# Edge stage of a two-layer graph network: the node product issued ahead of the edge product

## The chip, the cores and the metric

The kernel runs on one core of one Trainium2 chip. The metric is the device time of one execution in microseconds (us). The profile is of one further execution of the same program.

## The reference

The input is a graph of 3125 nodes with 256 features each and 50000 edges, given as source and target indices sorted by one end, with 16 features for each edge. Two layers are computed, each behind a layer norm with relu and each added to its input.

The first layer is the one that matters here. For every edge it takes the normalised features of its two end nodes and the edge's own features, and computes

```
h        = relu([node_i, node_j, edge] @ mW1 + mb1)      # 50000 x 512
messages = h @ mW2 + mb2
aggregated = segment_sum(messages, i)                    # 3125 x 256
updated  = relu([node, aggregated] @ uW1 + ub1) @ uW2 + ub2
```

The second layer applies three graph convolutions of 256 channels over the same edges, with a gelu between them.

## The kernel before

Four stages follow each other on the one core. The first (`sort_and_embed`) sorts the edges by source node into tiles of 128 edges and computes two tables of node products, A (kept in SBUF) and B (written to DRAM), so that the first matrix product of the messages is a sum of looked-up rows. The second (`edge_mlp`) is the one that is changed. The third (`build_and_update`) builds the matrix of edge counts and finishes the first layer, and the fourth (`graph_layers`) does the convolutions.

`edge_mlp` works through 440 edge tiles in 220 pairs (`PAIRS`). A pair p goes through these steps, each on its engine:

- SyncE loads the rows of the sorted list (L962), and GpSimd fetches the 512 values of B for each edge with an indirect DMA into one of eight buffers `brow` (L976), a buffer being free once DVE has added the pair that used it.
- DVE makes the one-hot matrices `oh` of two pairs at a time (`one_hots`, L1073).
- TensorE turns them, and the edge features (`turn(p)`, L999 and L1002), into `pTurn`; ScalarE copies them to SBUF as `turned` and `turned_e` (L1048, L1050).
- TensorE makes the edge product `edge(p)` (L1012, L1014): for each of the two tiles one bf16 product of the edge features and two products that pick the rows of A. The result stands in `pEdge`, of which there are two.
- DVE adds the B rows: `add_target(p)`, L1086, gives `pre`.
- ScalarE applies relu to the first tile (`hid_whole`, L1056) and to the second (`hid_upper`, L1060); DVE makes the remainder of the second tile, `hid_lower` (`lower_part(p)`, L1094).
- TensorE makes the node product `node(p)` (L1023, L1025, L1027): the hidden values of the 256 edges summed by node into `pNode`, of which there are two.
- DVE adds `pNode` to the running sums: `add_pair(p)`, L1104. Each raises the semaphore `sums_ready` by one; it stands at one before the first.

Each engine has its own program, and its order is written out by hand. Every loop counts steps i, and an engine works on different pairs in one step:

- TensorE (L1031 and on): `turn(i)`, `edge(i - 1)`, `node(i - 3)`; after every eighth step it loads the table offsets of the next eight pairs into registers (`blocks_of`).
- DVE (L1110 and on): in every second step `one_hots`, then `add_target(i - 1)`, `lower_part(i - 2)`, `add_pair(i - 4)`; every eighth `add_pair` loads registers first.
- ScalarE: the copies of pair i, then the two relus of pair i - 2.

The waits that the change touches are those of `node(p)`. It may overwrite `pNode[p % 2]` only when `add_pair(p - 2)` has read it, which is the first wait below; then it waits for the three hidden parts.

```
def node(p):
    if p >= 2:
        pe.wait_ge(sums_ready, p)
    pe.wait_ge(whole_ready, p + 1)
```

`edge(p)` waits for `turn_copied` of pair p and for `pre` of pair p - 2. `add_target(p)` waits for `edge(p)` and for its B rows, `lower_part(p)` for `hid_upper`, and `add_pair(p)` for `node(p)`. `turn(p)` waits for the one-hots, and for the copies of pair p - 2.

Of the kernel before, what the change touches and what calls it, by code (L numbers as in the profile page):

```python
# [40 lines left out]
PAIRS = E // (2 * P) + NW  # L41
# [29 lines left out]
def blocks_of(nc, eng, table, first, n):  # L71

    _, got = nc.values_load_multi_w_load_instructions(
        table[0:1, first:first + n], engines=[eng.engine], min_val=0, max_val=(NW - 1) * 2 * HID,
        skip_runtime_bounds_check_because="the map counts at most NW - 1 source blocks before a pair of tiles")
    return {first + k: w for k, w in enumerate(got)}
# [830 lines left out]
def edge_mlp(nc, io, dr, keep):  # L907


    with ExitStack() as stack:  # L910
# [45 lines left out]
        @block.sync  # L956
        def _(sp):
            for m in range(QUADS):
                if m >= LCS:
                    sp.wait_ge(pre_ready, 2 * (m - LCS + 1))  # L960
                    sp.wait_ge(cols_copied, m - LCS + 1)
                sp.dma_start(rows[:, m % LCS, :, :], dr.src_list[:, m * LC:(m + 1) * LC, :]  # L962
                             ).then_inc(rows_in[m % LCS], 16)
                if m == LCS:
                    sp.dma_start(ub2[:, :], io["L0_gnn_ub2"].partition_broadcast(P)).then_inc(ub_in, 16)
# [22 lines left out]
        @block.tensor  # L988
        def _(pe):
            mm = nc.tensor.matmul  # L990
            at = blocks_of(nc, pe, keep.pair_at, 0, GRP)

            def turn(p):
                q, j = divmod(2 * p, LC)
                pe.wait_ge(oh_ready, q + 1)
                if p >= 2:
                    pe.wait_ge(turn_copied, p - 1)
                for n in range(2):
                    nc.tensor.transpose(pT[p % 2][:, n * P:(n + 1) * P], oh_upper[:, q % OHQ, j + n, :, 1],  # L999
                                        keep.ident16[:, :])  # L1000
                for n in range(2):
                    last = nc.tensor.transpose(pT[p % 2][0:EW, (2 + n) * P:(3 + n) * P],  # L1002
                                               rows16[:, q % LCS, j + n, 4:4 + EW], keep.ident16[:, :])
                last.then_inc(turn_done, 1)

            def edge(p):
                pe.wait_ge(turn_copied, p + 1)
                if p >= 2:
                    pe.wait_ge(pre_ready, p - 1)
                for n in range(2):  # L1010
                    to = pE[p % 2][:, n * HID:(n + 1) * HID]
                    mm(to, turned_e[:, p % 2, n * P:(n + 1) * P], keep.we[:, :], start=True, stop=False)  # L1012
                    for k in range(2):
                        last = mm(to, turned[:, p % 2, n * P:(n + 1) * P],  # L1014
                                  keep.A[:, 2 * HID + k * HID:][:, bass.ds(at[p], HID)], start=False, stop=(k == 1))
                last.then_inc(edge_done, 1)

            def node(p):
                q, j = divmod(2 * p, LC)
# [3 lines that stand above are left out]
                mm(pN[p % 2][:, :], oh[:, q % OHQ, j, :].bitcast(F32), whole[:, p % WHOLE, :], start=True, stop=False)  # L1023
                pe.wait_ge(upper_ready, p + 1)
                mm(pN[p % 2][:, :], oh[:, q % OHQ, j + 1, :], upper[:, p % SPLIT, :], start=False, stop=False)  # L1025
                pe.wait_ge(lower_ready, p + 1)
                mm(pN[p % 2][:, :], oh[:, q % OHQ, j + 1, :], lower[:, p % SPLIT, :], start=False, stop=True  # L1027
                   ).then_inc(node_done, 1)

            pe.wait_ge(sums_ready, 1)  # L1030
            for i in range(PAIRS + 3):  # L1031
                if i < PAIRS:
                    turn(i)
                if 0 <= i - 1 < PAIRS:
                    edge(i - 1)
                if 0 <= i - 3 < PAIRS:
                    node(i - 3)
                if i % GRP == 0 and 0 < i < PAIRS:
                    at.update(blocks_of(nc, pe, keep.pair_at, i, min(GRP, PAIRS - i)))

# [980 lines left out]
```

## Time and profile before

| | us |
|---|---|
| three executions | 2262.16, 2262.19, 2258.57 |
| median | 2262.16 |
| profiled execution, its own time | 2260.36 |
| its span, first to last instruction | 2258.6 |
| TensorE busy over the span | 1905.3 (84%) |
| DVE busy | 1539.6 (68%) |
| GpSimd busy | 1250.9 (55%) |
| ScalarE busy | 794.1 (35%) |

A span runs from the first instruction to the last; the profiled execution's time is 1.8 us longer. Busy shares are means over four stages with different limits, so that a change in one stage must be read from that stage's rows. The granted clock is given as a share of full speed: 1.00 is 2.4 GHz and 0.50 is 1.2 GHz, and a value between is a mean of the two over the stretch.

### The profile page before, as it was taken

The page shows a single profiled execution, that of the slowest core. Times are in us where ns is not written, and L with a number is a line of the kernel's source. Part 1 is how long each engine was busy: PE and PEld are TensorE (multiplying, and loading weights), DVE is VectorE, ACT ScalarE, POOL GpSimd, SP SyncE. Part 2 cuts the span into 40 slices and gives each one's busy share as a digit, 9 for nine tenths or more (in the row PEclk, how much of TensorE's full clock was granted, in tenths as well). Part 3 has the DMA queues.
Part 4 walks back from the last instruction along what each step waited for, and adds up shares of the span by engine and source line. Part 5 has one row for each costly group of instructions (what it writes and reads, how often), then busy time and mean ns, then how long its engine had stood idle before and what let it go on. Part 6 is the DMA issues. An engine that isn't in the chain of part 4 may idle for free. (4 is left out here: it accounts for less than half of the span.)

```text
span 2258.6 us, 34094 instructions
## 1 busy us (share of the span) xinstructions
PE 1905.3 (84%) x8860; PEld 1269.8 (56%) x8860; DVE 1539.6 (68%) x4318; ACT 794.1 (35%) x1973; POOL 1250.9 (55%) x1461
## 2 busy tenths in 40 slices
PE   4375777676748999999999997998997999999999
PEld 2243444343424555555555554666665788788787
DVE  7666665555547888888888886888886535335333
ACT  0112121212114555555555553665666113012000
POOL 3666666665667777777777773898997300000000
PEclk7567776667669999999999997999998999999999
DMA  4011111111116666666666676221225333333333
GB/s 149 26 47 44 47 46 44 43 46 43 46 41 183 186 188 186 185 186 183 186 185 186 186 175 192 69 70 64 70 69 164 95 109 116 98 112 113 106 117 99
DMA packets 181733, 254.09 MB, mean 113 GB/s; under 512 B 29276, under 2 KB 144793, under 8 KB 181546
## 3 DMA queue, kind: packets, MB, share of 16 engines
q0 software_dynamic: 47888, 126.25, 20.5%
q1 hardware_dynamic: 104728, 102.31, 14.8%
q10 hardware_dynamic: 28930, 23.35, 3.2%
q8 instruction: 79, 1.29, 0.2%
q14 instruction: 108, 0.88, 0.1%
HBM read 202.35 MB, written 49.37 MB: 111 GB/s over the span
## 5 line engine op out<-in xcount | busy, mean ns | idle before, releaser
L976 POOL DMA_INDIRECT brow<-B_rows,rows x440 | 462.5, 1051 | 181.2 <-issue 97.2
L372 POOL DMA_INDIRECT src_list<-ring,ring_row x392 | 408.5, 1042 | 257.6 <-DVE ring L607 146.6
L1871 PE MATMUL pO<-F,y 128*128 128x512 f32 x1728 | 436.1, 406 | 8.9 <-DVE y L1696 5.3
L1871 PEld LDWEIGHTS pO<-F,y 128*128 128x128 f32 x1728 | 326.3, 189 | 88.4 <-DVE y L1696 5.6
L1014 PE MATMUL pEdge<-A,turned 128*128 x880 | 333.7, 490 | 0.0
L1086 DVE TENSOR_TENSOR pre<-pEdge,brow 128x1024 f32<-128x1024 f32 x220 | 268.7, 1221 | 66.2 <-PE pEdge L1014 47.9
L1234 POOL TENSOR_SCALAR src_oh<-iota,src_s 128x128 bf16<-128x128 bf16 x426 | 282.2, 678 | 49.5 <-PE pC L1403 37.3
L1023 PE MATMUL pNode<-hid_whole,oh 128*128 128x512 f32 x440 | 229.4, 603 | 36.6 <-issue 25.4
L1692 DVE CAST F<-raw 128x512 fp32r<-128x512 uint16 x432 | 173.4, 438 | 65.5 <-PE pO L1871 61.6
L1048 ACT ACTIVATE turned<-pTurn 128x256 fp32r<-128x256 bf16 x220 | 84.5, 384 | 312.2 <-PE pTurn L1002 300.8
L814 PE MATMUL pP<-U,upto 128*128 128x182 bf16 x385 | 55.1, 303 | 151.3 <-DVE posf L577 151.3
L1279 DVE TENSOR_SCALAR dst_oh<-iota_cw,dst_s 128x458 bf16<-128x458 f16 x568 | 181.5, 366 | 0.0
L1104 DVE SCALAR_TENSOR_TENSOR sums<-sums,going_on,pNode 128x512 f32 x220 | 162.9, 740 | 27.2 <-issue 26.1
L1403 PE MATMUL pC<-dst_oh,src_oh 128*128 128x458 bf16 x568 | 157.4, 362 | 26.2 <-SPq L1350 20.0
L1014 PEld LDWEIGHTS pEdge<-A,turned 128*128 128x128 f32 x880 | 171.6, 195 | 11.9
L1025 PE MATMUL pNode<-hid_upper,oh 128*128 128x512 f32 x220 | 175.2, 796 | 0.0
L1012 PE MATMUL pEdge<-we_rows,turned_e 96*128 96x512 bf16 x440 | 170.7, 388 | 1.9 <-issue 1.3
L1094 DVE SCALAR_TENSOR_TENSOR hid_lower<-pre,hid_upper 128x512 fp32r<-128x512 f32 x220 | 151.8, 690 | 0.0
L577 DVE CUSTOM_DVE_ANT_0 junk<-pP,U 128x182 bf16<-128x182 f32 x392 | 109.1, 339 | 49.8 <-remote 38.9
L1056 ACT ACTIVATE hid_whole<-pre 128x512 f32<-128x512 f32 x220 | 139.8, 636 | 5.5 <-DVE pre L1086 4.0
L607 DVE TENSOR_TENSOR ring<-rest,ring 128x112 bf16<-128x112 f32 x56 | 15.4, 275 | 180.6 <-ACT ring L411 172.6
L1487 ACT CAST c_rows<-pC 128x458 uint16<-128x458 f32 x175 | 94.6, 540 | 124.6 <-PE pC L1403 103.0
(290 smaller groups left out, 3140.6 us busy)
## 6 DMA issues: line engine op xcount, KB each, us to landing
raw<-C_rows SPq DMA_DIRECT2D x71, 768.0 KB, 4.4
C_rows<-c_rows ACTq DMA_DIRECT2D x175, 114.5 KB, 1.7
rows<-src_list SPq DMA_DIRECT2D x110, 100.0 KB
brow<-B_rows,rows POOLq DMA_INDIRECT x440
U_parts<-part_u SPq DMA_DIRECT2D x25, 256.0 KB, 2.0
B_rows<-bst SPq DMA_DIRECT2D x25, 256.0 KB
src_list<-ring,ring_row POOLq DMA_INDIRECT x392
sums<-U_parts SPq DMA_DIRECT2D x17, 256.0 KB, 6.3
```

What stands on the lines that cost most here:

```text
L372: nc.gpsimd.indirect_dma_start(dr.src_list[:, :, :].rearrange("p t w -> (p t) w"), bass.IndirectOffsetOnAxis(ap=ring_row[:, k % RING, t:t ...
L976: nc.gpsimd.indirect_dma_start(brow[:, t % BR, :], None, dr.B, bass.IndirectOffsetOnAxis(ap=rows_i[:, m % LCS, j, 1:2], axis=0)).then_inc( ...
L1012: mm(to, turned_e[:, p % 2, n * P:(n + 1) * P], keep.we[:, :], start=True, stop=False)
L1014: last = mm(to, turned[:, p % 2, n * P:(n + 1) * P], keep.A[:, 2 * HID + k * HID:][:, bass.ds(at[p], HID)], start=False, stop=(k == 1))
L1023: mm(pN[p % 2][:, :], oh[:, q % OHQ, j, :].bitcast(F32), whole[:, p % WHOLE, :], start=True, stop=False)
L1025: mm(pN[p % 2][:, :], oh[:, q % OHQ, j + 1, :], upper[:, p % SPLIT, :], start=False, stop=False)
L1086: v.tensor_tensor(pre[:, p % 2, :], pE[p % 2][:, :], brow[:, at_row:at_row + 2, :].rearrange("p t n -> p (t n)"), ALU.add).then_inc(pre_re ...
L1104: v.scalar_tensor_tensor(out=keep.sums[:, bass.ds(at[p], HID)], in0=keep.sums[:, bass.ds(at[max(p - 1, 0)], HID)], scalar=keep.going_on[:, ...
L1234: nc.gpsimd.tensor_scalar(src_oh[:, s % SLOTS, :], keep.iota16[:, :], src_s[:, s:s + 1], None, ALU.is_equal).then_inc(src_ready, 1)
L1279: v.tensor_scalar(dst_oh[:, s % SLOTS, :], iota_cw[:, :], dst_s[:, s:s + 1], None, ALU.is_equal).then_inc(dst_ready, 1)
L1692: v.tensor_copy(F[:, n % FS, :], raw[:, m % RAWS, n % RAWW, :]).then_inc(f_ready, 1)
L1871: last = mm(pO[m % 2][half][:, :], y[:, win, part, half * P:(half + 1) * P], F[:, n % FS, :], start=(win == 0 and part == 0), stop=False)
```

## The change

In each step TensorE's loop now issues the node product of pair i - 3 ahead of the edge product of pair i - 1. The waits of the products, their buffers, the other engines' programs and the place of the register loads stay as they are.

```
             for i in range(PAIRS + 3):
                 if i < PAIRS:
                     turn(i)
+                if 0 <= i - 3 < PAIRS:
+                    node(i - 3)
                 if 0 <= i - 1 < PAIRS:
                     edge(i - 1)
-                if 0 <= i - 3 < PAIRS:
-                    node(i - 3)
                 if i % GRP == 0 and 0 < i < PAIRS:
                     at.update(blocks_of(nc, pe, keep.pair_at, i, min(GRP, PAIRS - i)))
```

## Rows read from the trace of the kernel before

**Rows 1.** The edge stage's stretch: us, busy by engine (instructions), granted clock, DMA share, GB/s.

```profile
core 0: us, PE busy (x) PEld busy (x) DVE busy (x) ACT busy (x) POOL busy (x), PEclk, DMA share, GB/s
677.00:1370.20 693.20, 655.56 (x3061) 385.72 (x3061) 601.99 (x761) 389.49 (x1095) 503.63 (x573) 1.00 0.67 183
```

**Rows 2.** Waits between 676 and 1371 us: us in total, times, longest.

```profile
DVE pre L1086 <- PE pEdge L1014: 47.9, 93, 6.0
DVE sums L1104 <- issue: 26.1, 26, 1.6
PE pNode L1023 <- issue: 25.4, 21, 2.0
PE pNode L1023 <- DVE sums L1104: 9.8, 9, 3.8
```

**Rows 3.** Timeline of one undisturbed step: start, duration, engine, line, [idle before].

```profile
1001.70 1.22 DVE L1086 TENSOR_TENSOR pre<-pEdge,brow 128x1024 f32<-128x1024 f32 x1 [0.31 <-issue]
...
1003.06 0.38 PE L1012 MATMUL pEdge<-we_rows,turned_e 96*128 96x512 bf16 x1
...
1003.47 0.74 DVE L1104 SCALAR_TENSOR_TENSOR sums<-sums,going_on,pNode 128x512 f32 x1
...
1004.26 0.36 PEld L1023 LDWEIGHTS pNode<-hid_whole,oh 128*128 128x128 f32 x2
...
1005.76 0.29 PE L999 MATMUL pTurn<-ident,oh 128*128 128x128 bf16 x2
...
1006.00 0.38 PE L1012 MATMUL pEdge<-we_rows,turned_e 96*128 96x512 bf16 x1
```

**Rows 4.** Timeline of the stage's last edge product and the two node products behind it.

```profile
1368.65 0.39 PE L1012 MATMUL pEdge<-we_rows,turned_e 96*128 96x512 bf16 x1
...
1369.38 0.82 PE L1014 MATMUL pEdge<-A,turned 128*128 x2
...
1370.24 1.22 DVE L1086 TENSOR_TENSOR pre<-pEdge,brow 128x1024 f32<-128x1024 f32 x1 [0.23 <-PE pEdge L1014]
...
1371.38 0.68 DVE L1094 SCALAR_TENSOR_TENSOR hid_lower<-pre,hid_upper 128x512 fp32r<-128x512 f32 x1
...
1371.98 0.74 DVE L1104 SCALAR_TENSOR_TENSOR sums<-sums,going_on,pNode 128x512 f32 x1
...
1372.77 1.12 PE L1023 MATMUL pNode<-hid_whole,oh 128*128 128x512 f32 x2 [1.12 <-DVE sums L1104]
...
1374.20 1.02 PE L1023 MATMUL pNode<-hid_whole,oh 128*128 128x512 f32 x2
```

**Rows 5.** Timeline of TensorE at the stage's start: first edge product, gaps, a slow node product.

```profile
676.87 0.61 PE L1012 MATMUL pEdge<-we_rows,turned_e 96*128 96x512 bf16 x1 [0.40 <-ACT turned_e L1050]
...
678.22 1.41 PE L1014 MATMUL pEdge<-A,turned 128*128 x2
...
692.52 1.13 PE L1023 MATMUL pNode<-hid_whole,oh 128*128 128x512 f32 x2 [2.05 <-issue]
...
695.67 0.39 PE L1012 MATMUL pEdge<-we_rows,turned_e 96*128 96x512 bf16 x1 [1.31 <-issue]
...
701.00 2.08 PE L1023 MATMUL pNode<-hid_whole,oh 128*128 128x512 f32 x2 [3.77 <-DVE sums L1104]
...
703.73 0.44 PE L999 MATMUL pTurn<-ident,oh 128*128 128x128 bf16 x2
```

**Rows 6.** Sums of stretches: the sort stage, slices of it, and two near 700 us.

```profile
100.00:660.00 560.00, 380.94 (x1731) 223.96 (x1729) 329.83 (x1618) 106.62 (x296) 360.05 (x345) 0.71 0.14 45
...
690.00:701.00 11.00, 3.87 (x18) 1.81 (x16) 5.01 (x7) 3.66 (x10) 6.60 (x9) 1.00 0.61 175
701.00:704.30 3.30, 3.30 (x10) 1.75 (x10) 3.30 (x4) 0.00 (x0) 2.81 (x4) 0.50 0.56 161
...
180.00:200.00 20.00, 13.24 (x70) 8.12 (x70) 12.45 (x61) 4.27 (x12) 13.84 (x14) 0.76 0.16 49
...
600.00:620.00 20.00, 14.28 (x47) 7.19 (x47) 11.84 (x58) 4.37 (x12) 12.09 (x13) 0.57 0.15 47
```

More of the change, by code:

```diff
@@ L1033, in _ @@
                     turn(i)
+                if 0 <= i - 3 < PAIRS:
+                    node(i - 3)
                 if 0 <= i - 1 < PAIRS:
                     edge(i - 1)
-                if 0 <= i - 3 < PAIRS:
-                    node(i - 3)
                 if i % GRP == 0 and 0 < i < PAIRS:
```

## The prediction

> **What bounds the kernel now.** I read the busy time of the edge stage's stretch first, then the table of waits, then the timeline of one step, and last the stage's two ends, where the pipeline fills and drains. The first view says that TensorE is busy for 655.6 of 693.2 us at the full clock of 2.4 GHz [rows 1]; the stage is TensorE's. The waits confirm it: TensorE idles for 25.4 + 9.8 us ahead of a node product, nearly all around the register loads of every eighth pair, and nowhere else for long [rows 2]. The first edge product starts at 676.87 [rows 5] and the last, 219 steps on, at 1368.65 [rows 4]: 691.8 / 219 = 3.16 us a step. An undisturbed step takes 6.00 - 3.06 = 2.94 us [rows 3].
>
> The timeline shows something else, and it decides this change. In that step DVE's `sums` ends at 1003.47 + 0.74 = 1004.21, and the weights of the next node product are loaded at 1004.26, 0.05 us later [rows 3]. So the node product comes only just after the sum that frees its `pNode` buffer: TensorE is full, but the loop through DVE has hardly any slack. The waits in the code say which sum it is. `node(p)` needs `add_pair(p - 2)`. DVE does `add_pair(p - 2)` in the same step as, and behind, `add_target(p + 1)` and `lower_part(p)`; and `add_target(p + 1)` waits for `edge(p + 1)`.
>
> **The change part by part.** No instruction is added or removed: four transposes, six edge products and four node products a pair stay (counted as records, by the lines), no DMA is issued by TensorE, and no queue of SP or GpSimd is passed. What changes is how much work TensorE has between the end of `edge(p + 1)` and the start of `node(p)`.
>
> Before, behind `edge(p + 1)` come `node(p - 1)`, `turn(p + 3)` and `edge(p + 2)`, a whole step of 2.94 us, and then `node(p)`. DVE's three operations lie under it. After, behind `edge(p + 1)` comes `turn(p + 3)` alone, 6.00 - 5.76 = 0.24 us [rows 3], and then `node(p)`, which has to wait for all three. Behind the waiting `node(p)` stands `edge(p + 2)`, and for that wait DVE's next `add_target`, ScalarE's next copy, and through `pre` GpSimd's next fetches. So nothing can overlap: edge product, three DVE operations, node product, edge product form one closed loop, once a pair. It does not deadlock, as `edge(p + 1)` stands ahead of `node(p)` in TensorE's new order too.
>
> The trace of before shows one turn of this loop. After its last edge product the old kernel has no other to put under the wait, and `node(218)` waits for DVE [rows 4]. From that turn:
>
> - edge product, from its first start to its end: 1369.38 + 0.82 - 1368.65 = 1.55 us
> - to the start of `pre`: 1370.24 - 1370.20 = 0.04 us
> - `pre`, `hid_lower`, `sums` (1.22, 0.68 and 0.74, slightly overlapped) and the way back to TensorE: 1372.77 - 1370.24 = 2.53 us
> - node product, to the start of the next work: 1374.20 - 1372.77 = 1.43 us
>
> Together 5.55 us. To it comes DVE's register load ahead of every eighth `sums`: 26.1 us of idle in the stage, 26.1 / 219 = 0.12 us a pair [rows 2]. It lies on the loop now. TensorE's own register load, behind the edge product, costs nothing, since TensorE then waits some 2.3 us for DVE; without that cover it would be part of the 25.4 us of [rows 2]. `turn` is hidden by the same wait, and so is the one-hot of every second step, which DVE does while TensorE makes node and edge product. ScalarE's part of the step (copies and relus) starts as soon as `turn` is done, and its results are used a step later; it is busy for 389.5 us in 220 pairs [rows 1], 1.8 us a pair, well inside the step, and I cost it at nothing. The floor is 5.67 us a pair **at the full clock**.
>
> **The clock.** In this loop TensorE idles for about 2.53 + 0.04 - 0.24 = 2.3 of 5.67 us, where it now never stops for so long. Its clock has two levels, and this trace shows both under gaps. Gaps of 2.05 and 1.31 us near 692 us left it at 1.00 over the 11 us from 690 to 701; the gap of 3.77 us that followed is answered by 0.50 in the next 3.3 us [rows 5, 6]. The sort stage, in which TensorE is busy for 381 of 560 us (68%), runs at a mean of 0.71, with 20 us slices from 0.57 to 0.76 [rows 6]. At the low level the products cost more. The first edge product takes 678.22 + 1.41 - 676.87 = 2.76 us, and the node product at 701.00 takes 703.73 - 701.00 = 2.73 us [rows 5]. The loop is then 2.76 + 0.04 + 2.53 + 2.73 + 0.12 = 8.18 us, half a unit of clock costing 2.51 us. Between the two I take a straight line: 5.67 + 5.02 x (1 - clock).
>
> The clock during the new loop is the one thing that the trace does not show. Its bounds are 1.00 (nearest row: the gap of 2.05 us) and 0.50 (nearest row: the gap of 3.77 us). I take the sort stage's 0.71, because the busy share fits: at 0.71 a pair takes 5.67 + 5.02 x 0.29 = 7.13 us, of which TensorE would idle for 2.3, that is 68% busy, the sort stage's own share. The Trainium skill, TensorE: Matmul & The Clock Gate, section "A second HAM failure mode: psum-queue depth-cycling", tells of a kernel whose short idles between groups of matmuls make the clock swing between its two levels; the sort stage here agrees, with its 0.71.
>
> **The sum.** 219 steps x (7.13 - 3.16) = 869 us on the profiled execution's 2260.4 us, of which 2258.6 is its span: 3130 us. The median of the runs shown lies 1.8 us above the profiled one, so the forecast is 3131 us, 38% slower than before. The 35 us of TensorE's waits in [rows 2] are not subtracted again, since the new step is built whole and not on top of the old. The other stages stay: they start after this one, with the same data in place. By the sort stage's slices, 0.57 gives 7.83 us a pair and 2262 + 219 x 4.67 = 3285; 0.76 gives 6.87 and 3075. The likeliest case's own range is 3040 to 3290 us.
>
> **The rivals.**
>
> *The clock stays full.* Then 219 x (5.67 - 3.16) = 550 us, and the time is 2812 us. For it: gaps of 2.05 and 1.31 us left the clock at full [rows 5, 6], and a gap here is hardly longer. Against it: those were two gaps, not 219 in a row, and the sort stage falls. The Trainium skill, the same page, section "Why this matters for your kernels", warns only of idle gaps between bursts that are longer than the usual one here; by that rule this rival would hold. Chance 0.18.
>
> *The clock stays at the low level nearly all the time.* 219 x (8.18 - 3.16) = 1099 us, time 3361 us. For it: the sort stage has slices at 0.57, and every eighth pair has a gap of some 3.3 us, close to the 3.77 us that were followed by 0.50 [rows 5]. Against it: at the low level the same products fill more of the step, and the stretch from 701 to 704.3, in which TensorE was busy throughout at 0.50, was followed by the full clock of the stage's mean [rows 1, 6]. Chance 0.12.
>
> *It gets faster: the node product moves into slack.* If the sum that frees `pNode` were there by the end of `turn`, the node product would start earlier, and its results, one-hot buffers and sums would come free 1.4 us earlier for DVE; the 25.4 + 9.8 us that TensorE waits ahead of node products [rows 2] would be covered. That is worth 35 us at most: 2227 us. It decides from the point where DVE's chain behind an edge product is shorter than `turn`, 0.24 us, or was started by an earlier edge product than I read from the code. Against it stands the wait of `node(218)`, 2.6 us behind the last edge product [rows 4], and the 0.05 us of [rows 3]. Chance 0.03, which holds that the change does nothing to the order that the engine sees as well.
>
> **How the numbers follow.** Forecast 0.67, full clock 0.18, low clock 0.12, the other side 0.03. Point: 3131 us. The range must hold 8 in 10. It reaches down over the full clock's 2812 to 2795 and up to 3330, in which the low clock's case is left out for the most part; with the tails of the two that is about 0.15 outside. A measurement of this kernel can tell 0.2% from no change. All cases but the last are far slower: slower 0.97, same 0.01, faster 0.02.
>
> **What would show it.** In the table of waits a row of TensorE's `pNode` L1023 released by DVE's `sums` L1104, some 215 times and 2.2 to 2.6 us each, about 500 us in sum, in place of 9 times and 9.8 us; DVE's `pre` released by `pEdge` in nearly every step. In the timeline: `sums`, node product, edge product, `pre` one behind the other without overlap, and steps of about 5.6 us in stretches at full clock and 8.1 at half. The edge stage should last some 1560 us at a granted clock near 0.7; a clock of 1.00 there would confirm the loop and refute the clock term. TensorE's waits at register loads should be gone. What would make it wrong altogether: node products that start before the `sums` of the same step, or a step under 5 us; then the chain of semaphores is not what I read. The DVE operations should keep 1.22, 0.68 and 0.74 us; if they change, the 2.53 us was mis-sized.

## The result

The changed kernel takes 3071.1 us (median of 8 executions, 3060.5 to 3078.3) against 2262.0 us before: a ratio of 1.358, 95% interval 1.356 to 1.360. The forecast was 3131 us. The profiled execution took 3063.1 us with a span of 3061.3 us, at a mean granted clock of 0.831. One of the four executions of the kernel with a third `pNode` buffer, below, took 2851.3 us at a mean clock of 0.63; its figures leave that one out.

The sums of stretches of the kernel after show where the 803 us between the two profiled spans (3061.3 and 2258.6) lie. The columns are those of [rows 1].

```profile
core 0: us, PE busy (x) PEld busy (x) DVE busy (x) ACT busy (x) POOL busy (x), PEclk, DMA share, GB/s
0.00:677.00 677.00, 423.32 (x1943) 253.97 (x1943) 405.93 (x2000) 116.14 (x316) 412.06 (x408) 0.70 0.16 51
...
677.00:2175.00 1498.00, 969.27 (x3072) 496.18 (x3072) 610.55 (x765) 411.76 (x1099) 503.16 (x575) 0.81 0.31 85
2175.00:3061.00 886.00, 825.55 (x3845) 630.84 (x3845) 528.31 (x1554) 287.37 (x559) 333.40 (x478) 0.97 0.34 104
```

The sort stage and the two last stages are what they were; the last 886 us hold the same 3845 matmuls as the last 886 us of before. The edge stage alone grew. Its records of the edge product run from 676.9 to 1369.3 us before and from 679.4 to 2172.8 us after, so a pair went from 3.16 to (2172.8 - 679.4) / 219 = 6.82 us, and 219 x (6.82 - 3.16) = 802 us, which is the whole of it.

The waits of the edge stage, after (us in total, times, longest), answer to [rows 2]:

```profile
POOL brow L976 <- DVE pre L1086: 898.3, 212, 6.2
DVE pre L1086 <- PE pEdge L1014: 860.7, 216, 5.6
...
PE pNode L1023 <- DVE sums L1104: 520.0, 215, 3.4
```

TensorE waits for `sums` 215 times, 2.42 us each, where it did so 9 times before. DVE in turn waits for the edge product in 216 of 220 pairs. Each waits for the other, and GpSimd's fetches wait for DVE.

The timeline of two steps after (start, duration, engine, line), to be held against [rows 3] and [rows 4]:

```profile
1504.53 1.23 DVE L1086 TENSOR_TENSOR pre<-pEdge,brow 128x1024 f32<-128x1024 f32 x1 [4.08 <-PE pEdge L1014]
...
1505.68 0.68 DVE L1094 SCALAR_TENSOR_TENSOR hid_lower<-pre,hid_upper 128x512 fp32r<-128x512 f32 x1
...
1506.28 0.74 DVE L1104 SCALAR_TENSOR_TENSOR sums<-sums,going_on,pNode 128x512 f32 x1
...
1507.07 2.08 PE L1023 MATMUL pNode<-hid_whole,oh 128*128 128x512 f32 x2 [2.33 <-DVE sums L1104]
...
1509.80 0.54 PE L1012 MATMUL pEdge<-we_rows,turned_e 96*128 96x512 bf16 x1
...
1511.52 1.22 DVE L1086 TENSOR_TENSOR pre<-pEdge,brow 128x1024 f32<-128x1024 f32 x1 [4.50 <-PE pEdge L1014]
...
1513.26 0.74 DVE L1104 SCALAR_TENSOR_TENSOR sums<-sums,going_on,pNode 128x512 f32 x1
...
1514.06 1.13 PE L1023 MATMUL pNode<-hid_whole,oh 128*128 128x512 f32 x2 [2.33 <-DVE sums L1104]
```

`pre`, `hid_lower`, `sums`, then the node product, then the edge product, then `pre` again: one follows the other, and nothing else stands between. From `pre` to the node product it is 1507.07 - 1504.53 = 2.54 us, the 2.53 us that the drain of the old kernel showed. The node product at 1507.07 takes 2.73 us to the next work, as the slow one of [rows 5]; the next, at 1514.06, runs at the full rate. The clock in the pieces of these two steps:

```profile
1504.70:1507.07 2.37, 0.04 (x1) 0.00 (x0) 2.32 (x3) 1.88 (x5) 1.04 (x1) 0.92 0.09 18
1507.07:1509.80 2.73, 2.73 (x4) 1.18 (x5) 0.00 (x0) 0.00 (x0) 1.25 (x3) 0.50 0.61 151
1509.80:1511.32 1.52, 1.52 (x7) 0.94 (x6) 0.00 (x0) 0.00 (x0) 0.00 (x0) 0.90 0.28 113
1511.80:1514.06 2.26, 0.00 (x1) 0.00 (x1) 2.26 (x4) 1.84 (x5) 1.04 (x1) 1.00 0.00 0
1514.06:1515.48 1.42, 1.42 (x4) 0.67 (x4) 0.54 (x1) 0.00 (x0) 1.08 (x2) 1.00 0.41 72
```

The two waits are spent at 0.92 and 1.00. In the first of them the clock stands at 1.00 from 1505.50 to 1506.30 and at a mean of 0.75 from there to 1507.07, so it falls at the wait's end, and it is mostly the node product that pays: 2.73 us against 1.42. The two waits are of one length, 2.33 us, and only one was followed by the low level. Over the whole stage, waits of about 2.3 us were followed by a slow node product 153 times and by one at the full rate 34 times. What decides between them these runs do not show.

### The profile page after: what moved, and what is told of

It reads as the page before. It is cut to its first block and busy times, and to the rows that moved or that the text cites. A ratio compares the mean times of both kernels' runs of the same rounds, so it can differ in the third digit from the quotient of the medians.

```text
span 3061.3 us, 34094 instructions
## 1 busy us (share of the span) xinstructions
PE 2218.1 (72%) x8860; PEld 1381.0 (45%) x8860; DVE 1544.8 (50%) x4318; ACT 815.3 (27%) x1973; POOL 1248.6 (41%) x1461
## 5 line engine op out<-in xcount | busy, mean ns | idle before, releaser
L1023 PE MATMUL pNode<-hid_whole,oh 128*128 128x512 f32 x440 | 374.2, 946 | 526.8 <-DVE sums L1104 522.5
L1014 PE MATMUL pEdge<-A,turned 128*128 x880 | 403.1, 571 | 0.0
L1023 PEld LDWEIGHTS pNode<-hid_whole,oh 128*128 128x128 f32 x440 | 86.8, 247 | 559.9 <-DVE sums L1104 555.2
L1025 PE MATMUL pNode<-hid_upper,oh 128*128 128x512 f32 x220 | 273.0, 1241 | 0.0
L1014 PEld LDWEIGHTS pEdge<-A,turned 128*128 128x128 f32 x880 | 224.9, 256 | 21.7
L1012 PE MATMUL pEdge<-we_rows,turned_e 96*128 96x512 bf16 x440 | 220.5, 501 | 0.4 <-ACT turned_e L1050 0.4
L1104 DVE SCALAR_TENSOR_TENSOR sums<-sums,going_on,pNode 128x512 f32 x220 | 163.1, 741 | 18.3 <-issue 15.9
L814 PE MATMUL pP<-U,upto 128*128 128x182 bf16 x385 | 54.7, 301 | 149.1 <-DVE posf L577 147.3
L1060 ACT ACTIVATE hid_upper<-pre 128x512 fp32r<-128x512 f32 x220 | 134.8, 613 | 0.0
L1012 PEld LDWEIGHTS pEdge<-we_rows,turned_e 96*128 96x128 bf16 x440 | 53.7, 122 | 175.4 <-issue 174.8
```

The source lines that it names most:

```text
L1014: last = mm(to, turned[:, p % 2, n * P:(n + 1) * P], keep.A[:, 2 * HID + k * HID:][:, bass.ds(at[p], HID)], start=False, stop=(k == 1))
L1104: v.scalar_tensor_tensor(out=keep.sums[:, bass.ds(at[p], HID)], in0=keep.sums[:, bass.ds(at[max(p - 1, 0)], HID)], scalar=keep.going_on[:, ...
```

## The experiments

Each was run beside the kernel before, on the same chip as it. Four of them (those on one more pair, the third buffer, one operation less, and the eight matmuls) ran on one chip, where before took 2260.7 us. The other four ran on a second chip, where before took 2276.5 us; for them the ratio is given and carried to 2262 us.

### One more pair between the products

```
-            for i in range(PAIRS + 3):
+            for i in range(PAIRS + 4):
...
-                if 0 <= i - 3 < PAIRS:
-                    node(i - 3)
+                if 0 <= i - 4 < PAIRS:
+                    node(i - 4)
```

> The changed order (turn, node, edge) with the node product of pair i - 4 in place of pair i - 3. Theory (the node product waits for a sum that hangs on the edge product issued just before it): with one pair more between them the sum is long done, TensorE has a whole step of other work under DVE's three operations, and the time is that of before, 2262 us (2225 to 2275). Rival (node ahead of edge is itself bad for TensorE, by its pipeline or its clock): some 3070 us, as after.

Measured: 2263.9 us, ratio 1.001 (1.000 to 1.003). TensorE issues turn, node product, edge product, in the changed order, and loses nothing. Its edge products run from 679.3 to 1375.1, 3.18 us a pair against 3.16. A stretch of the stage of the length of [rows 1]:

```profile
677.00:1370.00 693.00, 668.30 (x3044) 367.97 (x3044) 603.03 (x757) 402.81 (x1091) 510.04 (x575) 0.99 0.65 183
```

So "node ahead of edge" costs nothing by itself. What costs is that pair i - 3 in that place depends on the edge product issued just before it.

### A third `pNode` buffer

```
-        pT = [g.ps(f"pTurn{n}", [P, 2 * HID], BF16) for n in range(2)]
+        pT = [g.ps("pTurn", [P, 2 * HID], BF16)] * 2
-        pN = [g.ps(f"pNode{n}", [P, HID]) for n in range(2)]
+        pN = [g.ps(f"pNode{n}", [P, HID]) for n in range(3)]
...
-                if p >= 2:
-                    pe.wait_ge(sums_ready, p)
+                if p >= 3:
+                    pe.wait_ge(sums_ready, p - 1)
```

The node product and the sum now take `pNode[p % 3]`. With one `pTurn` left, `turn(p)` waits for the copies of pair p - 1 in place of pair p - 2.

> The changed kernel with three pNode buffers (pTurn gives up one of its two for it), so that node(p) waits for add_pair(p - 3). Theory: the loop through sums is gone, but hid_lower of the same pair stands behind the same pre in DVE's order, so a shorter loop stays: edge product 1.55, way 0.04, pre and hid_lower 1.82, way 0.05, the last node matmul 0.24 = 3.70 us a pair at full clock: 2260 + 219 x (3.70 - 3.16) = 2380 us (2330 to 2480), TensorE's wait moved to L1027. Rival (the node product waits for its hidden values from the start, the buffer was free anyway): 3070 us.

Measured: 2409.1 us, ratio 1.065 (1.063 to 1.068), in the theory's interval and far from the rival's 3070. The edge products run from 675.2 to 1516.9, 3.84 us a pair against 3.70 expected, at a mean clock of 0.99. The waits of this kernel in the stage:

```profile
DVE pre L1086 <- PE pEdge L1014: 205.2, 215, 2.8
PE pNode L1027 <- DVE hid_lower L1094: 120.6, 217, 4.9
```

The wait for `sums` is gone, and the smaller one behind it has come up: the node product's last matmul waits for `hid_lower` of its pair, 0.56 us each time. Without the buffer wait some four fifths of the loss are gone ((3071 - 2409) / (3071 - 2262)), the clock's part among them; the data dependence is the other fifth. That the second `pTurn` buffer was given up with it costs nothing that shows: the next run keeps both and has the same step.

### The sum out of the loop, with two buffers

The changed kernel, DVE's step in another order:

```
+                if 0 <= i - 4 < PAIRS:
+                    add_pair(i - 4)
                 if 0 <= i - 1 < PAIRS:
                     add_target(i - 1)
                 if 0 <= i - 2 < PAIRS:
                     lower_part(i - 2)
-                if 0 <= i - 4 < PAIRS:
-                    add_pair(i - 4)
```

> The changed kernel, two pNode buffers as it has them, with DVE's step in the order add_pair, add_target, lower_part. Theory (the loop is made of what DVE does between an edge product and the node product behind it): the sum is now ahead of the edge product's wait and out of the loop, pre and hid_lower stay in it, so the time is that of the kernel with three pNode buffers, 2262 + 219 x (3.81 - 3.16) = 2405 us (2385 to 2430), without a third buffer. Rival (two pNode buffers are too few for this order, whatever DVE does): 2780 to 3070 us.

Measured: ratio 1.062 (1.060 to 1.063), that is 2401 us. The edge products run from 687.1 to 1528.8, 3.84 us a pair, the same step as with three buffers, and TensorE waits at the same place:

```profile
DVE pre L1086 <- PE pEdge L1014: 207.7, 207, 2.8
...
PE pNode L1027 <- DVE hid_lower L1094: 114.8, 207, 5.0
```

Two ways of taking `sums` out of the loop, one through the buffers and one through DVE's order, end at one step of 3.84 us. The loop is made of what DVE does between an edge product and the node product behind it.

### One DVE operation less in the loop

The changed kernel with `add_pair` ahead of `lower_part`, both still behind `add_target`.

> The changed kernel with DVE doing add_pair ahead of lower_part in each step. Theory: the loop loses hid_lower's 0.64 to 0.68 us, the last node matmul still finds it in time: 219 x 0.65 = 142 us less than after, 2930 us (2870 to 2970). Rival (the wait is for hid_lower or for ScalarE's relu, not for the sum): 3070 us or more.

Measured: 2777.8 us, ratio 1.228 (1.225 to 1.232), below the theory's interval. The wait shrank as foreseen, but the gain is 293 us and not 142. The timeline shows a step of 1509.57 - 1504.62 = 4.95 us at full clock, 0.6 less than the 5.55 of before's drain:

```profile
1504.62 1.12 PE L1023 MATMUL pNode<-hid_whole,oh 128*128 128x512 f32 x2 [1.73 <-DVE sums L1104]
...
1507.64 1.22 DVE L1086 TENSOR_TENSOR pre<-pEdge,brow 128x1024 f32<-128x1024 f32 x1 [2.46 <-PE pEdge L1014]
...
1509.57 1.12 PE L1023 MATMUL pNode<-hid_whole,oh 128*128 128x512 f32 x2 [1.73 <-DVE sums L1104]
```

and the rest is clock: the stage's mean is 0.91 here and 0.81 after.

```profile
677.00:1880.00 1203.00, 793.73 (x3059) 417.01 (x3059) 607.54 (x761) 410.75 (x1096) 480.65 (x575) 0.91 0.37 106
```

I had held the clock fixed in this expectation; it moved when the gap went from 2.33 to 1.73 us. In this kernel a slow node product followed 27 of 181 waits of about 1.7 us and 20 of 24 of about 2.9 us, which are the waits that DVE's register load lengthens. The next two runs part the two effects.

### The clock taken out

Eight matmuls behind each turn, in the changed kernel. They write where the next edge product starts afresh.

```
                 if i < PAIRS:
                     turn(i)
+                if 3 <= i < PAIRS:
+                    pe.wait_ge(pre_ready, i - 2)
+                    for _ in range(8):
+                        mm(pE[(i - 1) % 2][:, 0:HID], keep.ident16[0:EW, :], keep.we[:, :], start=True, stop=True)
```

> The changed kernel with eight matmuls of 512 columns (edge weights against the identity, into the pEdge buffer that the next edge product overwrites) behind each turn, 8 x 0.22 = 1.8 us under a wait of 2.3 us. The result is not changed by them. Theory (what lies above the full-clock loop of 5.67 us is the clock alone): granted clock 1.00 in the stage, 5.67 us a pair, 2812 us (2790 to 2835). Rival (the steps are longer than 5.67 us for another reason, the clock follows from it): 3070 us, and more by what the eight matmuls cost.

Measured: 2808.4 us, ratio 1.242 (1.240 to 1.244), in the theory's interval; the loop at full clock had been put at 2812. The edge products run from 677.5 to 1915.3, 5.65 us a pair. The stage's stretch and one step:

```profile
677.00:1910.00 1233.00, 1080.95 (x4790) 525.37 (x4790) 605.76 (x758) 410.56 (x1096) 503.38 (x574) 0.99 0.36 103
```

```profile
1504.57 1.89 PE L1037 MATMUL pEdge<-we_rows,ident 96*128 96x512 bf16 x8
...
1506.27 0.74 DVE L1108 SCALAR_TENSOR_TENSOR sums<-sums,going_on,pNode 128x512 f32 x1
...
1507.06 1.12 PE L1023 MATMUL pNode<-hid_whole,oh 128*128 128x512 f32 x2 [0.60 <-DVE sums L1108]
```

The eight take 1.89 us of a wait that was there anyway; the node product still starts when `sums` is done; and 1736 more matmuls make the kernel 263 us faster than after. The node product before this one started at 1501.50, 5.56 us earlier. That a kernel with more work on its busiest engine is faster is the clock's part, measured by itself: 3071 - 2808 = 263 us.

The same with the shorter loop of the run before (six matmuls, as its wait is shorter):

> DVE doing add_pair ahead of lower_part as in the run with 2778 us, and six matmuls of 512 columns behind each turn (1.3 us under a wait of 1.7 us). Their results are overwritten. Theory: at full clock the loop is 5.67 - 0.64 = 5.03 us, so 2262 + 219 x (5.03 - 3.16) = 2672 us (2655 to 2695), 135 to 140 us below the filler kernel's 2808; the 292 us between after and the 2778 us were 137 of loop and the rest clock. Rival (the order of DVE's two operations is worth the whole 292 us by itself): 2520 us.

Measured: ratio 1.186 (1.184 to 1.188), that is 2684 us, and 5.13 us a pair (687.9 to 1811.6). So with the clock held, DVE's order is worth 5.65 - 5.13 = 0.52 us a pair, 114 us, a little under the 0.60 of one step above (5.55 - 4.95) and the 0.64 of the expectation. Part of what is missing is DVE's register load: its idle time ahead of `sums` is 29.3 us here against 15.8 with eight matmuls and the old order of DVE, 0.06 us a pair. The 5.65 and the 5.13 are of different chips; the shorter loop above had its 3.84 us on both. The clock was at full here:

```profile
700.00:1800.00 1100.00, 971.55 (x4281) 474.67 (x4280) 599.68 (x751) 403.47 (x1075) 468.41 (x562) 1.00 0.41 114
```

Without the fillers the two kernels differ by 6.82 - 5.51 = 1.31 us a pair (the shorter loop's edge products ran from 680.9 to 1886.6). The remaining 0.79 us is the clock that the shorter gap gave back.

### A better version?

Two runs tried to turn the reading into a gain: if the sum comes only 0.05 us ahead of the node product [rows 3], an earlier sum might remove TensorE's waits at register loads.

> The kernel before with DVE's step in the order add_pair, add_target, lower_part. Theory (before, the sum arrives 0.05 us ahead of the node product, and the 35 us that TensorE waits at register loads come from that): with the sum a DVE step earlier part of the 35 us goes: 2230 to 2255 us. Rival (those waits are TensorE's own register loads): 2262 us, no change. DVE is 87% busy here, so waiting for node(i - 4) ahead of add_target may also cost something: up to 2290 us.

> Turn, node product of pair i - 4, edge product of pair i - 1 on TensorE, with DVE's step in the order add_pair, add_target, lower_part. Here node(i - 4) ends early in TensorE's step. Theory: the sum of the same pair follows it without holding up pre, TensorE's waits at register loads shrink, 2225 to 2255 us. Rival (register loads of TensorE set them): 2262 us.

Measured: ratios 1.006 (1.004 to 1.007) and 1.007 (1.006 to 1.008). Both are slightly slower, by 12 to 16 us. The gain that both expectations put first did not come; the first had allowed for a cost as well (up to 2290 us), and that is what came. TensorE's waits ahead of the node product, 25.4 + 9.8 us before [rows 2], are gone in the first kernel and 7.2 + 2.4 us in the second, which speaks for the sum and against TensorE's own register loads as their cause. But other waits came in their place. In the first kernel the steps are (1406.9 - 688.5) / 219 = 3.28 us and these waits are new or longer, in the stretch from 700 to 1360:

```profile
DVE pre L1086 <- remote: 60.4, 30, 4.1
...
PE pEdge L1012 <- ACT turned_e L1050: 32.1, 16, 3.6
```

and in the second kernel this one:

```profile
DVE sums L1104 <- PE pNode L1027: 48.8, 24, 3.3
```

With `add_pair` first, a late node product holds up `sums` and with it `pre` and everything behind it, in 24 steps of the second kernel. For the first of the two the trace does not name what released `pre`, and the cause stays open. No version here beats the kernel before.

## Why the prediction was right

The direction, the place and the mechanism came out as written, and the time lay 60 us under the forecast, inside the range. The clock term came out otherwise than worked out, by two errors that partly cancel; that the forecast lay within 2% is in part luck. Step by step:

- **The closed loop.** Foreseen from the waits in the code and the drain in [rows 4]. Shown by the waits of the profile after (215 waits, 520.0 us, where some 215 and about 500 were named), and by experiment from both sides: one more pair of distance removes the loss, and taking `sums` out of the loop, by either of two ways, removes four fifths of it.
- **Its size at full clock.** 5.67 us a pair foreseen, 5.65 measured with the clock held. The single steps of the drain were a full measurement of a loop that the old kernel goes through only once. DVE's register load, 0.12 us a pair in the sum, is 15.9 us of idle after, 0.07 us a pair.
- **The clock.** This is the term that was mis-sized. I took a mean of 0.71 from the sort stage because the busy share fitted; the stage ran at 0.81. The busy share was near, 969 of 1498 us or 65% against the 68% foreseen, but it did not fix the clock: the kernel with `add_pair` ahead of `lower_part` was busy for 794 of 1203 us, 66%, at 0.91. The sort stage also has other gaps, among them 26 waits of 4.2 us on average (L814 for DVE, 109.2 us between 100 and 660 us). The straight line was wrong too, in the other direction: at 0.81 it gives 5.67 + 5.02 x 0.19 = 6.62 us, and the step was 6.82. It holds only if wait and work see the same clock. They don't: the low level begins at the end of the wait and lies over the node product. The matmul group L1025 averages 1242 ns after, against 799 ns with the clock held, and 165 of its 220 records last over 1.2 us: three quarters of the node products ran slow, in a stage whose mean clock says that the low level held 38% of the time. The two errors partly cancel: 7.13 us a pair foreseen, 6.82 measured, 219 x 0.31 = 68 us. That is the distance between the forecast and the profiled execution's 3063 us. The prediction also says that TensorE now never stops for as long as 2.3 us; it did so at least once, for 3.77 us [rows 5].

The two groups of rows behind these means, first of after, then of the kernel with fillers:

```profile
L1025 PE MATMUL pNode<-hid_upper,oh 128*128 128x512 f32 x218 | 270.7, 1242 | 0.0
```

```profile
L1025 PE MATMUL pNode<-hid_upper,oh 128*128 128x512 f32 x218 | 174.1, 799 | 0.0
```

- **The rivals.** Full clock would have given 2812 us; the kernel with fillers is that case and took 2808. Gaps of 2.05 and 1.31 us at full clock [rows 5] did not carry over to a gap of 2.3 us in every step. The Trainium skill, TensorE: Matmul & The Clock Gate, section "Why this matters for your kernels", advises against idle gaps between bursts of matmuls, at a length above the usual gap of this loop. Here a gap of 2.33 us in every step was followed by the low level in most steps, and the measurement decides. The case of the low clock throughout (3361 us) was 290 us off. The faster case needed a sum ready within 0.24 us; it came after 2.5.
- **Costed at nothing.** TensorE's register loads, the turn, the one-hots and ScalarE's part were hidden as far as 5.65 against 5.67 us can show. The stages behind kept their 886 us.

## What to carry to other kernels

Between in-order engines, count for every wait how much other work stands between the thing waited for and the waiting instruction, on its own engine; with two buffers, moving an instruction by one place can take that from a whole step to nothing, and the step becomes the sum of the chain in place of the longest engine. The drain of a pipeline, where the covering work has run out, measures that chain ahead of time. A gap opened on TensorE can be paid twice, once as a wait and again as a slower clock on the work behind it: here 546 us and 263 us. It need not be: with three `pNode` buffers the gap of 0.56 us in each step left the clock at 0.99.

## What the runs showed of the hardware

Matmuls whose results nobody reads made the kernel faster: eight of 512 columns in a wait of 2.3 us raised the stage's clock from 0.81 to 0.99 and saved 263 us. And a gap 0.6 us shorter (1.73 against 2.33 us) went with a clock of 0.91 in place of 0.81, which was worth more (0.79 us a pair) than the 0.52 us that the loop itself lost.
